# A recommendation head on eight cores: the bias in 1024-byte pieces, the projection weights loaded last, and a re-ordered handover between pooling and projection

## The chip, the cores and the metric

The kernel runs on all 8 cores of one Trainium2 chip. Each core takes 128 of the 1024 batch rows and works alone; nothing is exchanged. The time is the device time in microseconds (us) of the slowest core, as the median of the runs shown.

## The reference, cut to what matters

```
mask    = sequence_ids != 0                                  # (1024, 200)
seq_emb = where(mask, emb[clip(sequence_ids - 1, 0)], 0)     # emb is (12500, 512)
pooled  = seq_emb.sum(1) / max(mask.sum(1), 1)
user    = pooled @ W_rec.T + b_rec                           # (1024, 512)
retr    = emb[retrieved_indices].mean(1)                     # (1024, 512), 50 indices a row
gate    = sigmoid(concat([user, retr]) @ gate_W.T + gate_b)
fused   = gate * user + (1 - gate) * retr
logits  = fused @ proj_W.T + proj_b                          # (1024, 12500)
```

All data is float32.

## The kernel before, in words

**Counting.** No row is gathered. TensorE first makes, from one-hot codes of the ids, a table that says how often each of the 12500 items (98 tiles of 128 items) occurs in each batch row, once for the history and once for the retrieved items. Filler matmuls (`keep_busy`) stand ahead of it and between its groups.

**Pooling.** The embedding table then streams through the chip once, in 49 units of 512 KB (two tiles of 128 items x 512 columns each). For each unit u ScalarE rounds the raw floats to a high part (`split_high`, L362), VectorE subtracts it to get a low part (`split_low`, L547), VectorE and ScalarE turn counts into weights (`hist_weight`, L541, and `retr_weight`, L354), and TensorE adds 8 matmuls of 512 columns (`sum_part`, L665): history and retrieval, high and low, two tiles. High and low parts have four slots (`PARTS`), so `split_high(u)` waits until TensorE has finished unit u-4 (`unit_used`). In the last `TAIL` = 2 units TensorE does the history first; then it does the retrieval of unit 47, transposes `pooled` (L737), and does the retrieval of unit 48 while ScalarE copies the transposed `pooled`. VectorE makes `pooled` (L615) from the history sum, behind the low parts of the first two projection units.

**The middle.** 32 small matmuls for `user` (L745), 32 each for the two halves of the gate (L756, L762). ScalarE adds biases and applies the sigmoid (`gate`, L449). For each quarter o of the 512 columns VectorE multiplies and adds (L629, L630), rounds the mix to `mix_high` (L631) and subtracts to `mix_low` (L632); then it raises `mix_ready`, for which TensorE waits ahead of quarter o in block 0.

**Projection.** 25 blocks of 512 output columns (the last one 212). A block takes two units of projection weights, split into high and low as before, and 12 matmuls (L779 high*high, L780 high*low, L781 low*high). The bias is added by one matmul a block (L691), over three bf16 parts of the bias that lie in three rows of `bias_row`; such matmuls are issued four at a time, ahead of blocks 0, 2, 6, 10, 14 and 18, and one alone ahead of block 22 for block 24. ScalarE copies each block to `stage` and stores two blocks at a time.

**Transfers.** SyncE's queue issues all loads in the order of `load_order()`. Units go to 16 slots of `raw`, each free again once the low part of its last user is made; the first 8 projection units and then 8 of every 24 go to `raw_extra`, whose slots are free from the end of the counting. In the order before, one of those 8 is issued after every fourth embedding unit from unit 20 on. The bias travels apart: it is loaded as 125 rows of 100 floats, split into bf16 parts by VectorE at unit 16 (`split_bias`, L555 to L559), stored to a DRAM scratch by ScalarE's queue at unit 20 (375 pieces of 200 bytes, L368) and read back at unit 36 into `bias_row`.

Of the kernel before, what the change touches and what calls it, by code (L numbers as in the profile page):

```python
# [54 lines left out]
NCOL = 512  # L55
NBLK = -(-ITEMS // NCOL)
LAST_COLS = ITEMS - (NBLK - 1) * NCOL
BIAS_P, BIAS_N = 125, 100


QUARTERS = 4
# [7 lines left out]

RAW, EXTRA, PARTS = 16, 8, 4  # L70

TAIL = 2

COUNT_AT = 2
BIAS_STORE, BIAS_LOAD = 20, 36
# [5 lines left out]


STORES = [sum(i % STAGE == s for i in list(range(NBLK // 2)) + [NBLK // 2 - 1, NBLK // 2]) for s in range(STAGE)]
assert NBLK % QUARTERS == 1 and ROWS == P and TILE_IDS <= P and HI % 2 == 0 and BIAS_P * BIAS_N == ITEMS and TAIL < PARTS
assert SEQ < RETR_WEIGHT and TOPK < RETR_WEIGHT
assert 4 * EXTRA * 2 * HID <= 2 * G * ONEHOTS * 2 * (LO_WORDS + HI_WORDS)

EARLY = (2 * 2 * G * ONEHOTS * (LO_WORDS + HI_WORDS) + 2 * (LO_WORDS + SIDE * HI_WORDS + P + DUP * 2 * ROWS)
         + (2 * 4 + 5 * 2) * 2 * ROWS + 2 * HI * ROWS)
SPARE = EARLY - 4 * (EXTRA * 2 * HID + STAGE * 2 * NCOL + 2 * HID + 5 * KT * ROWS) - 2 * BIAS_COLS  # L90


def group_tables(g):
# [31 lines left out]

def load_order():


    order, w = [], E_UNITS
    for u in range(E_UNITS):  # L130
        order.append(u)
        if u == GATE_AFTER:
            order.append("gate")
        if u >= RAW + 4 and u % 4 == 0 and w < E_UNITS + EXTRA:
            order.append(w)
            w += 1
    return order + list(range(w, UNITS))


def build(nc, ids, emb, w_rec, b_rec, w_gate, b_gate, w_proj, b_proj, out):  # L140
    bias_dram = nc.dram_tensor("bias_dram", (3, ITEMS), BF16, kind="Internal").ap()
    with ExitStack() as ctx:
        def sb(name, shape, dt, stack=ctx):
            return stack.enter_context(nc.sbuf_tensor(name, shape, dt))

        def sem(name):
            return ctx.enter_context(nc.semaphore(name))
# [8 lines left out]
        brec_sb = sb("brec_sb", [P, KT], F32)  # L156
        bgate_sb = sb("bgate_sb", [P, KT], F32)
        bias_sb = sb("bias_sb", [P, BIAS_N], F32)
        bias_part = sb("bias_part", [P, 3, BIAS_N], BF16)
        row_i = sb("row_i", [P, 1], I32)  # L160
        is_hist = sb("is_hist", [P, 1], F32)
        is_retr = sb("is_retr", [P, 1], F32)
# [24 lines left out]
        with ExitStack() as later:  # L187
            raw_extra = sb("raw_extra", [P, EXTRA, 2 * HID], F32, later)
            bias_row = sb("bias_row", [P, BIAS_COLS], BF16, later)
            stage = sb("stage", [P, STAGE, 2 * NCOL], F32, later)  # L190
# [86 lines left out]
        mix_ready = sem("mix_ready")  # L277
        block_taken = sem("block_taken")

        block = ctx.enter_context(nc.Block())  # L280
# [38 lines left out]
        def _(act):  # L319
# [51 lines left out]
            def load_bias():  # L371
                act.wait_ge(bias_stored, 16)
                whole = bias_dram[:, 0:(NBLK - 1) * NCOL].rearrange("j (n c) -> j n c", c=NCOL)
                for r in range(QUARTERS):
                    act.dma_start(bias_row[QUARTER * r:QUARTER * r + 3, 0:NBLK // QUARTERS * NCOL],
                                  whole[:, r::QUARTERS, :]).then_inc(bias_loaded, 16)
                act.dma_start(bias_row[0:3, NBLK // QUARTERS * NCOL:], bias_dram[:, (NBLK - 1) * NCOL:])\
                    .then_inc(bias_loaded, 16)

            def take_logits(n):  # L380
                s, half = n // 2 % STAGE, n % 2
# [45 lines left out]


            split_high(E_UNITS)
            split_high(E_UNITS + 1)  # L430
            for half in range(2):
                act.wait_ge(pooled_turned, half + 1)
                nc.scalar.activation(pooled_t[:, 2 * half:2 * half + 2, :], pooled_turn[:, half, :, :],
# [4 lines left out]
            for o in range(KT):  # L438
# [3 lines left out]
                if o == 1:  # L442
                    act.wait_ge(retr_turned, 1)
                    nc.scalar.activation(retr_t[:, :, :], retr_turn, ACT.Copy).then_inc(retr_t_ready, 1)
            split_high(E_UNITS + 2)
            split_high(E_UNITS + 3)
            for o in range(KT):
                act.wait_ge(gate_done, o + 1)
                nc.scalar.activation(gate[:, o, :], gate_sum[o], ACT.Sigmoid,  # L449
                                     bias=bgate_sb[:, o:o + 1]).then_inc(gate_ready, 1)  # L450

            for n in range(NBLK):
                for w in (2 * n + PARTS, 2 * n + PARTS + 1):
# [12 lines left out]
        def _(dve):  # L466
# [77 lines left out]
            def split_low(u):  # L544

                dve.wait_ge(high_ready, u + 1)
                nc.vector.tensor_tensor(low[:, u % PARTS, 0:width(u)], raw_of(u)[:, 0:width(u)],  # L547
                                        high[:, u % PARTS, 0:width(u)].bitcast(F32), ALU.subtract)\
                    .then_inc(low_ready, 1)
# [56 lines left out]
                    split_bias()  # L606


            split_low(E_UNITS)
            split_low(E_UNITS + 1)  # L610
            dve.wait_ge(hist_done, 1)
            dve.wait_ge(length_ready, 1)
            for half in range(2):
                cols = slice(half * HID // 2, (half + 1) * HID // 2)
                nc.vector.tensor_scalar(pooled[:, cols], hist_sum[:, cols], recip[:, :], None, ALU.mult)\  # L615
                    .then_inc(pooled_ready, 1)
            dve.wait_ge(retr_t_ready, 1)
            for o in range(KT):
                dve.wait_ge(user_ready, o + 1)
                nc.vector.tensor_tensor(mix[:, o, :], user[:, o, :], retr_t[:, o, :], ALU.subtract)\  # L620
                    .then_inc(dve_step, 1)
            steps[0] += KT
            split_low(E_UNITS + 2)
            split_low(E_UNITS + 3)
            dve.wait_ge(dve_step, steps[0])
            for o in range(KT):

                dve.wait_ge(gate_ready, o + 1)
                then(nc.vector.tensor_tensor(mix[:, o, :], mix[:, o, :], gate[:, o, :], ALU.mult))  # L629
                then(nc.vector.tensor_tensor(mix[:, o, :], mix[:, o, :], retr_t[:, o, :], ALU.add))  # L630
                then(nc.vector.tensor_copy(mix_high[:, o, :], mix[:, o, :]))  # L631
                nc.vector.tensor_tensor(mix_low[:, o, :], mix[:, o, :], mix_high[:, o, :].bitcast(F32),  # L632
                                        ALU.subtract).then_inc(mix_ready, 1)
            for u in range(E_UNITS + PARTS, UNITS):
                split_low(u)

        @block.tensor
        def _(pe):
# [43 lines left out]

            def add_bias(first):

                for n in range(first, min(first + QUARTERS, NBLK)):
                    if n >= len(logits):

                        pe.wait_ge(block_taken, n - len(logits) + 1)
                    rows = slice(QUARTER * (n % QUARTERS), QUARTER * (n % QUARTERS) + 3)
                    col = n // QUARTERS * NCOL  # L690
                    nc.tensor.matmul(logits[n % 8][:, 0:block_cols(n)], ones[rows, :],  # L691
                                     bias_row[rows, col:col + block_cols(n)], start=True, stop=False)
# [74 lines left out]
            pe.wait_ge(bias_loaded, 16 * (QUARTERS + 1))  # L767
            add_bias(0)
            for n in range(NBLK):
                if n % QUARTERS == QUARTERS // 2:  # L770
                    add_bias(n + QUARTERS // 2)
                cols, to = block_cols(n), logits[n % 8][:, 0:block_cols(n)]
                for k in range(KT):
                    u, t = E_UNITS + (n * KT + k) // 2, k % 2
                    if n == 0:
                        pe.wait_ge(mix_ready, k + 1)
                    pe.wait_ge(low_ready, u + 1)
                    w_high, w_low = (part[:, u % PARTS, t * cols:(t + 1) * cols] for part in (high, low))
                    nc.tensor.matmul(to, mix_high[:, k, :], w_high, start=False, stop=False)  # L779
                    nc.tensor.matmul(to, mix_high[:, k, :], w_low, start=False, stop=False)  # L780
                    last = nc.tensor.matmul(to, mix_low[:, k, :], w_high, start=False, stop=k == KT - 1)  # L781
                    if t == 1:
                        last.then_inc(unit_used, 1)
# [45 lines left out]
```

## Time and profile before

| | us |
|---|---|
| device time, median of 3 runs (lowest, highest) | 205.51 (205.43, 206.35) |
| device time of the profiled execution | 206.41 |
| span of its slowest core, 1 (cores from 203.3 to 204.6) | 204.6 |
| TensorE busy in that span | 196.9 (96%) |
| VectorE, ScalarE busy | 161.0, 156.5 |
| granted TensorE clock | 1.000 (core 0: 0.998) |
| moved by DMA | 61.38 MB, mean 300 GB/s |
| an embedding unit from issue to landing, median of 49 | 19.0 |

The span runs from the first to the last instruction of a core. Stages on core 1, from its start: counting to 29 us, pooling to 118, the middle to 131.7, projection to 202. A busy share is an average over these stages. Matmuls overlap in the records (a record is longer than the distance to the next start), so TensorE's pace is read from starts.

### The profile page before, as it was taken

To read this page: it belongs to the slowest core of one execution; us is meant where nothing else is said; L and a number is where in the kernel's file an instruction comes from. 1 tells how busy PE (TensorE), PEld (TensorE's weight loads), DVE (VectorE), ACT (ScalarE), POOL (GpSimd) and SP (SyncE) were. 2 spreads that over 40 slices of the span, in tenths; PEclk is the share of its full clock that TensorE was granted. 3 is DMA by queue.
4 is the path that set the end of the run, shared out by engine and by line. 5 is a ranking of instruction groups with operands and counts; after the bars stand their busy time and mean duration, and the time that the engine had idled before them with its cause. 6 is when DMAs were issued, how large, how long until landed. Compare 5 with 4: busy or idle time off the path is not lost.

```text
span 204.6 us, 3013 instructions; the slowest of 8 cores (203.3 to 204.6 us)
## 1 busy us (share of the span) xinstructions
PE 196.9 (96%) x1125; PEld 157.2 (77%) x1125; DVE 161.0 (79%) x215; ACT 156.5 (76%) x212; POOL 1.4 (1%) x9
## 2 busy tenths in 40 slices
PE   7978899999999999999999989999999999999994
PEld 2367778788888888888888779878878787878874
DVE  4999987997897777787766826678878898787970
ACT  2899989978777777768757636278989898898961
POOL 2000000000000000000000000000000000000000
PEclk9999999999999999999999999999999999999999
DMA  3999999999999999999999999999999999999423
GB/s 82 325 305 295 352 313 311 338 336 325 320 353 305 266 272 282 321 299 329 343 297 311 335 360 318 332 342 314 364 298 300 323 320 306 297 324 369 182 111 124
DMA packets 17607, 61.38 MB, mean 300 GB/s; under 512 B 2672, under 2 KB 3256, under 8 KB 17336
## 3 DMA queue, kind: packets, MB, share of 16 engines
q1 hardware_dynamic: 15106, 54.63, 84.8%
q10 hardware_dynamic: 2486, 6.55, 8.1%
q8 instruction: 9, 0.15, 0.3%
q14 instruction: 6, 0.05, 0.1%
HBM read 54.70 MB, written 6.47 MB: 299 GB/s over the span
## 4 chain that ended last, share of the span: by engine, by line
PE 72%; DVE 13%; DMA 12%; ACT 1%; issue 1%; DVEq 0%; ACTq 0%
PE psum L665 30%; PE psum L779 12%; PE psum L781 11%; PE psum L780 11%; DMA raw<-emb 11%; DVE lo_word L517 4%; DVE hi_word L507 3%; DVE lo_word L533 2%; DVE low L547 2%; PE psum L762 2%; PE psum L756 2%; PE psum L745 2%; PE psum L654 2%; DMA raw_ids<-ids 1%; PE psum L691 1%; ACT high L362 1%
## 5 line engine op out<-in xcount | busy, mean ns | idle before, releaser
L362 ACT ACTIVATE high<-raw 128x1024 fp32r<-128x1024 f32 x81 | 85.8, 1059 | 25.1 <-PE psum L665 13.9
L547 DVE TENSOR_TENSOR low<-raw,high 128x1024 fp32r<-128x1024 f32 x81 | 99.0, 1222 | 7.5 <-ACT high L362 6.7
L665 PE MATMUL psum<-high,weight 128*128 128x512 f32 x196 | 53.0, 390 | 0.1
L665 PE MATMUL psum<-low,weight 128*128 128x512 f32 x196 | 52.7, 389 | 0.0
L665 PEld LDWEIGHTS psum<-high,weight 128*128 128x128 f32 x196 | 36.5, 188 | 8.0 <-ACT counts L331 0.6
L665 PEld LDWEIGHTS psum<-low,weight 128*128 128x128 f32 x196 | 36.8, 188 | 7.7
L779 PE MATMUL psum<-high,weight 128*128 128x512 f32 (+1 forms) x100 | 39.4, 394 | 0.0
L781 PE MATMUL psum<-high,weight 128*128 128x512 f32 (+1 forms) x100 | 38.6, 386 | 0.0
L780 PE MATMUL psum<-low,weight 128*128 128x512 f32 (+1 forms) x100 | 38.5, 385 | 0.0
L541 DVE CAST weight<-counts 128x256 fp32r<-128x256 uint8 x49 | 14.3, 292 | 16.3 <-ACT high L362 15.8
L547 DVE TENSOR_TENSOR low<-raw_extra,high 128x1024 fp32r<-128x1024 f32 (+1 forms) x18 | 20.6, 1155 | 4.4 <-ACT high L362 4.1
L779 PEld LDWEIGHTS psum<-high,weight 128*128 128x128 f32 x100 | 18.8, 188 | 5.2 <-issue 1.1
L781 PEld LDWEIGHTS psum<-high,weight 128*128 128x128 f32 x100 | 18.8, 188 | 3.9
L780 PEld LDWEIGHTS psum<-low,weight 128*128 128x128 f32 x100 | 18.8, 188 | 3.6
L362 ACT ACTIVATE high<-raw_extra 128x1024 fp32r<-128x1024 f32 (+1 forms) x18 | 17.8, 1000 | 4.7 <-PE psum L781 4.7
L354 ACT ACTIVATE weight<-counts 128x256 fp32r<-128x256 uint8 x48 | 19.2, 401 | 0.0
L654 PEld LDWEIGHTS psum<-hi_word,lo_word 125*128 125x128 fp8e5 x256 | 12.0, 97 | 5.3 <-DVE lo_word L533 5.0
L386 ACT ACTIVATE stage<-psum 128x512 f32<-128x512 f32 (+1 forms) x25 | 14.3, 571 | 2.3 <-PE psum L781 2.3
L654 PE MATMUL psum<-hi_word,lo_word 125*128 125x98 fp8e5 x256 | 13.0, 207 | 2.9 <-DVE lo_word L533 2.4
L696 PE MATMUL psum<-ones 128*128 128x512 bf16 x46 | 12.6, 428 | 1.2 <-POOL ones L310 1.2
L331 ACT ACTIVATE counts<-psum 128x784 uint16<-128x784 f32 (+1 forms) x16 | 10.4, 740 | 0.9 <-PE psum L654 0.9
L348 ACT ACTIVATE hi_word<-hi_word,word_shift,word_factor 128x2352 uint16<-128x2352 uint16 (+1 forms) x5 | 10.5, 2101 | 0.4 <-DVE hi_word L507 0.4
(67 smaller groups left out, 80.1 us busy)
## 6 DMA issues: line engine op xcount, KB each, us to landing
raw<-emb SPq DMA_DIRECT2D x49, 512.0 KB, 19.0
raw<-w_proj SPq DMA_DIRECT2D x32, 512.0 KB, 20.4
raw_extra<-w_proj SPq DMA_DIRECT2D x16, 512.0 KB, 19.5
logits<-stage ACTq DMA_DIRECT2D x11, 512.0 KB, 8.6
wgate_sb<-w_gate SPq DMA_DIRECT2D x1, 2048.0 KB, 19.6
wrec_sb<-w_rec SPq DMA_DIRECT2D x1, 1024.0 KB, 19.5
logits<-stage ACTq DMA_DIRECT2D x2, 256.0 KB, 2.2
raw_extra<-w_proj SPq DMA_DIRECT2D x2, 212.0 KB, 24.9
```

Source lines behind the costliest of these rows:

```text
L348: nc.scalar.activation(words, words, ACT.Relu, scale=word_factor[:, :], bias=word_shift[:, :])\
L354: nc.scalar.activation(weight[:, u % PARTS, :, 1, :], count_bytes[:, 2 * u:2 * u + 2, 1, :], ACT.Copy).then_inc(retr_weight_ready, 1)
L362: nc.scalar.activation(high[:, u % PARTS, 0:width(u)], raw_of(u)[:, 0:width(u)], ACT.Copy).then_inc(high_ready, 1)
L386: nc.scalar.activation(stage[:, s, half * NCOL:half * NCOL + block_cols(n)], logits[n % 8][:, 0:block_cols(n)], ACT.Copy).then_inc(block_t ...
L541: nc.vector.tensor_copy(weight[:, u % PARTS, :, 0, :], count_bytes[:, 2 * u:2 * u + 2, 0, :])\
L547: nc.vector.tensor_tensor(low[:, u % PARTS, 0:width(u)], raw_of(u)[:, 0:width(u)], high[:, u % PARTS, 0:width(u)].bitcast(F32), ALU.subtract)\
L654: last = nc.tensor.matmul(table[:, i % TABLE_SLOTS, j, 0:HI], lo_bytes[0:TILE_IDS, g % ONEHOTS, half * SIDE + r, :], hi_bytes[0:TILE_IDS, ...
L665: last = nc.tensor.matmul(to, weight[:, u % PARTS, t, which, :], part[:, u % PARTS, t * HID:(t + 1) * HID], start=tile == 0 and part is hi ...
L696: nc.tensor.matmul(hist_sum.rearrange("p (a b) -> p a b", b=P), ones[:, :], ones[:, :].unsqueeze(1).broadcast_to([P, HID // P, P]), start= ...
L779: nc.tensor.matmul(to, mix_high[:, k, :], w_high, start=False, stop=False)
L780: nc.tensor.matmul(to, mix_high[:, k, :], w_low, start=False, stop=False)
L781: last = nc.tensor.matmul(to, mix_low[:, k, :], w_high, start=False, stop=k == KT - 1)
```

## The change

It has five parts.

1. The bias is padded and handled as 25 rows of 512: loaded as 25 rows of 2048 bytes, split in five VectorE instructions of 25x512 (before 125x100), stored as 75 pieces of 1024 bytes. `bias_part` moves into memory that the one-hot codes used.
2. `load_order()` is plain: all 49 embedding units (with the gate and recurrent weights after the 16th, as before), then all projection units.
3. `TAIL` is 3: the retrieval of units 46 and 47 now stands between the end of the history and the transposes of `pooled`. VectorE makes `pooled` ahead of the low part of unit 49; of the first four projection units only one is split before the middle (two before), the low part of the fourth comes after the mix.
4. ScalarE rounds `mix_high` (`mix_top`), VectorE makes the low part of quarter o-1 after quarter o's sum (`mix_rest`), and TensorE waits for `mix_high` and `mix_low` apart.
5. Block 24's bias matmul joins the group ahead of block 18, which then has five.

```diff
-BIAS_P, BIAS_N = 125, 100
+BIAS_P, BIAS_N = NBLK, NCOL
-TAIL = 2
+TAIL = 3
 def load_order():
-    order, w = [], E_UNITS
-    for u in range(E_UNITS):
-        order.append(u)
-        if u == GATE_AFTER:
-            order.append("gate")
-        if u >= RAW + 4 and u % 4 == 0 and w < E_UNITS + EXTRA:
-            order.append(w)
-            w += 1
-    return order + list(range(w, UNITS))
+    units = list(range(UNITS))
+    return units[:GATE_AFTER + 1] + ["gate"] + units[GATE_AFTER + 1:]
...
+            def mix_top(o):
+                act.wait_ge(mix_whole, o + 1)
+                nc.scalar.activation(mix_high[:, o, :], mix[:, o, :], ACT.Copy).then_inc(mix_high_ready, 1)
...
             split_high(E_UNITS)
-            split_high(E_UNITS + 1)
             for half in range(2):
                 act.wait_ge(pooled_turned, half + 1)
...
-            split_high(E_UNITS + 2)
-            split_high(E_UNITS + 3)
+            for u in range(1, PARTS):
+                split_high(E_UNITS + u)
             for o in range(KT):
                 act.wait_ge(gate_done, o + 1)
                 nc.scalar.activation(gate[:, o, :], gate_sum[o], ACT.Sigmoid,
                                      bias=bgate_sb[:, o:o + 1]).then_inc(gate_ready, 1)
+                if o > 0:
+                    mix_top(o - 1)
+            mix_top(KT - 1)
...
-            split_low(E_UNITS)
-            split_low(E_UNITS + 1)
             dve.wait_ge(hist_done, 1)
...
                 nc.vector.tensor_scalar(pooled[:, cols], hist_sum[:, cols], recip[:, :], None, ALU.mult)\
                     .then_inc(pooled_ready, 1)
+            split_low(E_UNITS)
...
+            split_low(E_UNITS + 1)
             split_low(E_UNITS + 2)
-            split_low(E_UNITS + 3)
             dve.wait_ge(dve_step, steps[0])
+            def mix_rest(o):
+                dve.wait_ge(mix_high_ready, o + 1)
+                nc.vector.tensor_tensor(mix_low[:, o, :], mix[:, o, :], mix_high[:, o, :].bitcast(F32), ALU.subtract)\
+                    .then_inc(mix_low_ready, 1)
             for o in range(KT):
                 dve.wait_ge(gate_ready, o + 1)
                 then(nc.vector.tensor_tensor(mix[:, o, :], mix[:, o, :], gate[:, o, :], ALU.mult))
-                then(nc.vector.tensor_tensor(mix[:, o, :], mix[:, o, :], retr_t[:, o, :], ALU.add))
-                then(nc.vector.tensor_copy(mix_high[:, o, :], mix[:, o, :]))
-                nc.vector.tensor_tensor(mix_low[:, o, :], mix[:, o, :], mix_high[:, o, :].bitcast(F32),
-                                        ALU.subtract).then_inc(mix_ready, 1)
-            for u in range(E_UNITS + PARTS, UNITS):
+                nc.vector.tensor_tensor(mix[:, o, :], mix[:, o, :], retr_t[:, o, :], ALU.add).then_inc(mix_whole, 1)
+                if o > 0:
+                    mix_rest(o - 1)
+            mix_rest(KT - 1)
+            for u in range(E_UNITS + PARTS - 1, UNITS):
                 split_low(u)
...
-                for n in range(first, min(first + QUARTERS, NBLK)):
+                for n in range(first, NBLK if first + QUARTERS == NBLK - 1 else first + QUARTERS):
...
-                if n % QUARTERS == QUARTERS // 2:
+                if n % QUARTERS == QUARTERS // 2 and n + QUARTERS // 2 < NBLK - 1:
                     add_bias(n + QUARTERS // 2)
...
                     if n == 0:
-                        pe.wait_ge(mix_ready, k + 1)
+                        pe.wait_ge(mix_high_ready, k + 1)
                     pe.wait_ge(low_ready, u + 1)
...
+                    if n == 0:
+                        pe.wait_ge(mix_low_ready, k + 1)
                     last = nc.tensor.matmul(to, mix_low[:, k, :], w_high, start=False, stop=k == KT - 1)
```

## Rows read from the trace of the kernel before

**Rows 1.** Spans and granted clock of the cores (three of eight).

```profile
core 1: 204.6 us, clock 1.000
...
core 6: 204.5 us, clock 1.000
core 7: 204.6 us, clock 1.000
```

**Rows 2.** The chain in order of time, core 1: start, length, work.

```profile
38.59 50.90 PE psum L665 x224
```

**Rows 3.** Timeline of the end of pooling, core 1: start, length, engine, instruction, idle before.

```profile
113.33 1.06 ACT L362 ACTIVATE high<-raw 128x1024 fp32r<-128x1024 f32 x1 [0.75 <-DMA raw<-emb]
...
115.77 2.35 DVE L547 TENSOR_TENSOR low<-raw_extra,high 128x1024 fp32r<-128x1024 f32 x2
...
118.05 0.87 DVE L615 TENSOR_SCALAR pooled<-psum,recip 128x256 f32<-128x256 f32 x2
```

**Rows 4.** TensorE's timeline at the same place, core 1.

```profile
116.99 0.62 PE L665 MATMUL psum<-low,weight 128*128 128x512 f32 x2
118.58 0.72 PE L737 MATMUL psum<-ident,pooled 128*128 128x128 f32 x3 [0.96 <-DVE pooled L615]
```

**Rows 5.** TensorE's timeline at the same place, core 6.

```profile
116.83 0.61 PE L665 MATMUL psum<-low,weight 128*128 128x512 f32 x2
117.80 0.83 PE L737 MATMUL psum<-ident,pooled 128*128 128x128 f32 x4 [0.35 <-DVE pooled L615]
```

**Rows 6.** TensorE's timeline at the same place, core 7.

```profile
117.09 0.61 PE L665 MATMUL psum<-low,weight 128*128 128x512 f32 x2
117.86 0.83 PE L737 MATMUL psum<-ident,pooled 128*128 128x128 f32 x4
118.44 0.48 PE L665 MATMUL psum<-high,weight 128*128 128x512 f32 x1
```

**Rows 7.** Timeline of block 0's last quarter, core 1: weight load, then matmuls.

```profile
133.92 0.19 PEld L779 LDWEIGHTS psum<-high,weight 128*128 128x128 f32 x1 [0.26 <-DVE weight L632]
...
133.93 0.49 PE L779 MATMUL psum<-high,weight 128*128 128x512 f32 x1
134.26 0.40 PE L780 MATMUL psum<-low,weight 128*128 128x512 f32 x1
```

**Rows 8.** TensorE's timeline around a bias group of four, then around the single one.

```profile
183.03 0.39 PE L781 MATMUL psum<-high,weight 128*128 128x512 f32 x1
183.35 0.39 PE L691 MATMUL psum<-bias_row,ones 3*128 3x512 bf16 x4
...
184.01 0.40 PE L780 MATMUL psum<-low,weight 128*128 128x512 f32 x1
...
194.48 0.39 PE L781 MATMUL psum<-high,weight 128*128 128x512 f32 x1
...
195.33 0.39 PE L780 MATMUL psum<-low,weight 128*128 128x512 f32 x1
```

**Rows 9.** Groups by line and shape: count | busy us, mean ns | idle before.

```profile
L362 ACT ACTIVATE high<-raw 128x1024 fp32r<-128x1024 f32 x81 | 85.8, 1059 | 25.1 <-PE psum L665 13.9 <-DMA raw<-emb 5.5 <-PE psum L781 5.5
...
L449 ACT ACTIVATE gate<-psum,bgate_sb 128x128 f32<-128x128 f32 x4 | 1.5, 368 | 3.8 <-PE psum L762 3.8
...
L632 DVE TENSOR_TENSOR weight<-mix,weight 128x128 fp32r<-128x128 f32 x4 | 1.2, 292 | 0.1
...
L558 DVE TENSOR_TENSOR bias_sb<-bias_sb,bias_part 125x100 f32<-125x100 f32 x1 | 0.3, 262 | 0.0
...
L559 DVE CAST bias_part<-bias_sb 125x100 bf16<-125x100 f32 x1 | 0.2, 215 | 0.0
```

**Rows 10.** Stretches of core 1: busy of each engine, clock, DMA share, GB/s.

```profile
65.00:83.00 18.00, 18.00 (x81) 14.88 (x81) 14.25 (x20) 13.52 (x21) 0.00 (x0) 1.00 1.02 278
83.00:100.00 17.00, 17.00 (x77) 14.08 (x76) 12.79 (x19) 12.18 (x19) 0.00 (x0) 1.00 1.00 324
```

**Rows 11.** Who waited for whom, core 6, 188 to 204 us: total, times, longest.

```profile
ACT high L362 <- DMA raw<-w_proj: 1.3, 2, 0.8
```

More of the change, by code:

```diff
@@ L83 @@
 STORES = [sum(i % STAGE == s for i in list(range(NBLK // 2)) + [NBLK // 2 - 1, NBLK // 2]) for s in range(STAGE)]
-assert NBLK % QUARTERS == 1 and ROWS == P and TILE_IDS <= P and HI % 2 == 0 and BIAS_P * BIAS_N == ITEMS and TAIL < PARTS
+assert NBLK % QUARTERS == 1 and ROWS == P and TILE_IDS <= P and HI % 2 == 0 and TAIL < PARTS
 assert SEQ < RETR_WEIGHT and TOPK < RETR_WEIGHT
-assert 4 * EXTRA * 2 * HID <= 2 * G * ONEHOTS * 2 * (LO_WORDS + HI_WORDS)
+assert 4 * EXTRA * 2 * HID + 2 * (BIAS_COLS + 3 * BIAS_N) <= 2 * G * ONEHOTS * 2 * (LO_WORDS + HI_WORDS)
 EARLY = (2 * 2 * G * ONEHOTS * (LO_WORDS + HI_WORDS) + 2 * (LO_WORDS + SIDE * HI_WORDS + P + DUP * 2 * ROWS)
          + (2 * 4 + 5 * 2) * 2 * ROWS + 2 * HI * ROWS)
-SPARE = EARLY - 4 * (EXTRA * 2 * HID + STAGE * 2 * NCOL + 2 * HID + 5 * KT * ROWS) - 2 * BIAS_COLS
+SPARE = EARLY - 4 * (EXTRA * 2 * HID + STAGE * 2 * NCOL + 2 * HID + 5 * KT * ROWS) - 2 * (BIAS_COLS + 3 * BIAS_N)
 def group_tables(g):
@@ L126, in load_order @@
 def load_order():
-    order, w = [], E_UNITS
-    for u in range(E_UNITS):
-        order.append(u)
-        if u == GATE_AFTER:
-            order.append("gate")
-        if u >= RAW + 4 and u % 4 == 0 and w < E_UNITS + EXTRA:
-            order.append(w)
-            w += 1
-    return order + list(range(w, UNITS))
+    units = list(range(UNITS))
+    return units[:GATE_AFTER + 1] + ["gate"] + units[GATE_AFTER + 1:]
 def build(nc, ids, emb, w_rec, b_rec, w_gate, b_gate, w_proj, b_proj, out):
-    bias_dram = nc.dram_tensor("bias_dram", (3, ITEMS), BF16, kind="Internal").ap()
+    bias_dram = nc.dram_tensor("bias_dram", (3, BIAS_P * BIAS_N), BF16, kind="Internal").ap()
     with ExitStack() as ctx:
@@ L158, in build @@
         bias_sb = sb("bias_sb", [P, BIAS_N], F32)
-        bias_part = sb("bias_part", [P, 3, BIAS_N], BF16)
         row_i = sb("row_i", [P, 1], I32)
@@ L189, in build @@
             bias_row = sb("bias_row", [P, BIAS_COLS], BF16, later)
+            bias_part = sb("bias_part", [P, 3, BIAS_N], BF16, later)
             stage = sb("stage", [P, STAGE, 2 * NCOL], F32, later)
@@ L276, in build @@
         gate_ready = sem("gate_ready")
-        mix_ready = sem("mix_ready")
+        mix_whole = sem("mix_whole")
+        mix_high_ready = sem("mix_high_ready")
+        mix_low_ready = sem("mix_low_ready")
         block_taken = sem("block_taken")
@@ L376, in load_bias @@
                                   whole[:, r::QUARTERS, :]).then_inc(bias_loaded, 16)
-                act.dma_start(bias_row[0:3, NBLK // QUARTERS * NCOL:], bias_dram[:, (NBLK - 1) * NCOL:])\
+                act.dma_start(bias_row[0:3, NBLK // QUARTERS * NCOL:], bias_dram[:, (NBLK - 1) * NCOL:ITEMS])\
                     .then_inc(bias_loaded, 16)
+            def mix_top(o):
+                act.wait_ge(mix_whole, o + 1)
+                nc.scalar.activation(mix_high[:, o, :], mix[:, o, :], ACT.Copy).then_inc(mix_high_ready, 1)
             def take_logits(n):
@@ L814 @@
         w_proj[2 * n:2 * n + 2, :, :2 * cols] = w_t[..., n * NCOL:n * NCOL + cols].reshape(2, P, 2 * cols)
+    b_proj = np.zeros((BIAS_P, BIAS_N), x["L0_rec_proj_b"].dtype)
+    b_proj.reshape(-1)[:ITEMS] = x["L0_rec_proj_b"]
     shared = {
@@ L818 @@
         "b_gate": np.ascontiguousarray(x["L0_rec_gate_b"].reshape(KT, P).T), "w_proj": w_proj,
-        "b_proj": np.ascontiguousarray(x["L0_rec_proj_b"].reshape(BIAS_P, BIAS_N)),
+        "b_proj": b_proj,
     }
```

## The prediction, as it was written before the run

> **What bounds the kernel now.** I read the spans first: eight equal cores at the full granted clock, 203.3 to 204.6 us, cores 1, 6 and 7 within 0.2 us of one another [rows 1]. So only what all of the late cores gain counts. Then the table of busy times: TensorE works 196.9 of 204.6 us. The chain in order of time shows what that is: from 38.6 us on, 224 matmuls in 50.90 us, 0.2272 us from start to start, without a break [rows 2]. ScalarE's high parts wait for TensorE before all else (13.9 + 5.5 of 25.1 us of idle time, [rows 9]). A change can therefore pay only where TensorE itself stands still, or by taking matmuls away. I looked for those places, and found three.
>
> **The handover (parts 2 and 3 of the change).** On core 1 the last two pooling matmuls start at 116.99 us, the transposes at 118.58 [rows 4]. Without a wait they would start after two steps of 0.2272 and a change of operand kind, which costs 0.09: in [rows 8] the first bias matmul comes 183.35 - 183.03 = 0.32 us after the block's last instead of 0.23. So 116.99 + 0.55 = 117.54 would be free, and TensorE loses 1.04 us. The same on core 6: 117.80 - (116.83 + 0.55) = 0.42 [rows 5]; on core 7: 117.86 - (117.09 + 0.55) = 0.22 [rows 6]. The cause is in [rows 3]: `pooled` (0.87 us for both halves) starts the moment VectorE has finished the low parts of units 49 and 50 (115.77 + 2.35 = 118.12; overlapping records), though the history was complete before. And those were late because ScalarE got unit 48 only from the DMA (0.75 us idle before the high part at 113.33). Inside the four transposes another 0.07 is lost: 0.58 us from their first start to the next pooling matmul [rows 6], for the second half of `pooled`.
>
> After the change `pooled` waits for nothing but the history. With `TAIL` 3 the history ends one unit share, 4 x 0.2272 = 0.91 us, earlier, and 8 matmuls = 1.82 us stand between it and the transposes. `pooled` needs 0.87 plus two handshakes of 0.1 (its first half ends at 118.05 + 0.44, the transposes start 0.09 later, [rows 3, 4]); both halves are there with 0.7 us to spare. The cover would go if the low part of unit 48 came late: TensorE needs it 0.91 us earlier than now. Undisturbed, ScalarE starts on unit 48 when unit 44 is used; on core 1 that is 28 matmuls before the end of the last two of [rows 4], 117.44 - 28 x 0.2272 = 111.1 us. High part 1.06 [rows 9], weights about 0.3, low part 1.2 (half of 2.35, [rows 3]) make 113.7; the history comes to it at about 115.1. That holds if the DMA delivers unit 48 by 111, 2.3 us ahead of now. Dropping eight 512 KB units from in front of it does that: 4.19 MB at the 324 GB/s of the undisturbed stretch [rows 10] is 13 us of transfer moved behind it. I take the whole loss away: 1.04 + 0.07 on core 1, 0.42 + 0.07 on core 6, 0.22 + 0.07 on core 7. Bounds: 0 and 1.11.
>
> What queues behind: the low part of unit 49 now stands behind `pooled` and ahead of the mix's subtractions, where VectorE has idle time. ScalarE makes three high parts (3.2 us, [rows 9]) instead of two after `user`; it ends about when the first gate quarter is done, as TensorE's 64 gate matmuls (7 us) cover it. Cost taken: 0; if that cover fails, up to one high part, 1.06.
>
> **The mix (part 4).** The last quarter's weight load waited 0.26 us for `mix_low` (L632), but the matmuls show less: 133.93 to 134.26 is 0.33 instead of 0.227, so 0.10 us lost [rows 7]. After the change VectorE has three operations of 0.29 a quarter instead of four, and the rounding takes ScalarE about 0.37 (the sigmoid of the same shape, [rows 9]) in the gap it has between two gates. Following the quarters with 0.1 for each handshake, `mix_high` of quarter 3 is ready 0.8 us and `mix_low` 0.9 us ahead of use. Gain 0.10. Bounds: a loss of 4 x 0.1 if each new handshake were exposed, a gain of 0.26. The low part of unit 52 now follows the mix, some 1.2 us ahead of its use; nothing.
>
> **The bias group (part 5).** From the last matmul of a block to the second of the next a group of four costs 184.01 - 183.03 - 2 x 0.2272 = 0.53, the single one 195.33 - 194.48 - 0.45 = 0.40 [rows 8]. The single one goes; a fifth member costs (0.53 - 0.40) / 3 = 0.04, or 0.09 if it runs at its 212 columns' length. Gain 0.32. Bounds 0.25 and 0.40. It needs block 16 copied out before block 18, which ScalarE has long done.
>
> **The bias's way (part 1).** VectorE's five instructions grow from 100 to 512 elements: casts 0.215, subtractions 0.262 now [rows 9], at most half a 1024-element subtraction (1.2 us, [rows 3]) each then, so 0.3 to 1.8 us more around 56 us. The four slots let the splits run three units, 5.4 us, ahead of TensorE, high and low part take 2.3 of it, so some 3 us of lead cover that. Cost 0; uncovered it would be the 1.8. The transfer matters more. While the 375 pieces are stored, the core's DMA gets 278 GB/s instead of 324 [rows 10]: 18 x (1 - 278/324) = 2.6 us of supply lost. If that goes by pieces (75 are left), 2.1 us come back; if by bytes, nothing does. The nearer row is the first: 200-byte pieces are all that distinguishes that stretch. On TensorE's path it brings 0, since TensorE does not wait for loads there, but it is what keeps the projection's loads ahead of an earlier TensorE.
>
> The Trainium skill (DMA: Bandwidth & Descriptors, "Why a DMA increments its semaphore by 16 and not by 1") says that a copy is spread over the largest number up to 16 that divides the outer sizes. By that 125 rows went over 5 of 16 engines, 75 pieces each, and 25 rows still go over 5, with 15 each: the spreading doesn't improve, only the number. By it the dip would last a fifth of its 18 us; no row here shows the engines.
>
> **Loads last (part 2), the risk.** The total is the same and the queue is never idle in the rows, DMA share 1.0 in both stretches [rows 10]. If the queue ran empty in pooling, because only 16 slots feed it, the eight deferred units would be missing at the end. Slots come free 16 units x 1.82 = 29 us ahead of use and a load takes 19.0 us to land (the page's median for them), so I expect no gap. Later, the slots of units 74 to 76 wait for the low parts of 50 to 52, and that of 52 now comes after the mix, at about 134 us instead of ahead of it; a dozen loads issued before stand in front, which keep the engines busy for more than that, and these three are used after 160 us. Cost 0.
>
> **The sum.** Core 1: 1.04 + 0.07 + 0.10 + 0.32 = 1.53; core 6: 0.42 + 0.49 = 0.91; core 7: 0.22 + 0.49 = 0.71. New spans: 203.1, 203.6, 203.9. The slowest was 204.6, so the profiled execution gains 0.7: 206.41 becomes 205.7. The runs shown have a median 0.9 below it; which core is the last changes from run to run, so I take the mean of the two that would be left behind, 0.81: 205.51 - 0.8 = 204.7.
>
> **Rivals.** *A, the slowest core gains it all.* If the last core is as a rule the one whose unit 48 came late, as core 1 here, the gain is 1.0 to 1.6: 204.2. For: `pooled` stood behind low parts that the DMA delayed, and late cores are late by it. Against: core 7, just as late, lost only 0.22. *B, nothing.* The ends differ by the final store's landing, or the earlier hist needs low 48 too soon and TensorE waits there instead (within the 0.9 us by which it is due earlier): gain 0 to 0.4, 205.3. *C, slower: projection loads late in blocks 23 and 24.* On core 6 ScalarE already waited twice for them, 0.8 us at most, [rows 11]. Its splits run three units of 6 x 0.2272 ahead, 4.1 us, of which they take 2.4; so some 0.9 us of lead is left. TensorE comes 0.9 earlier there. Let the net supply lost be L (what pooling leaves unused, less what the bias returns). The earlier start uses the lead up, so core 6 ends at 204.5 - 0.9 + L; from L = 1.0 us the kernel is slower than now. Eight units are 13 us of transfer; should 2.2 of it be lost, 204.5 - 0.9 + 2.2 = 205.8, 1.2 above the slowest now: 206.7. For: the deferral and [rows 11]; against: DMA share and the returned 2.1.
>
> **Numbers.** Forecast (gain 0.4 to 1.0) 0.45, A 0.30, B 0.17, C 0.08. A measurement of this kernel tells 0.5%, 1.03 us, from no change. A lies beyond 1.03 in nearly all cases and the forecast in a few, so faster is 0.36; C is slower, 0.08; the rest, 0.56, is the same. The range takes in A and B and a little of C: 203.8 to 206.0; the forecast's own is 204.5 to 205.1.
>
> **What would show it.** Right: the transposes start 0.55 us after the start of the last two pooling matmuls on every core, with no idle time by `pooled`; no high part of units 41 to 48 waits for the DMA; one bias group of five; the distance from 133.9's pair is 0.227; the 278 GB/s dip shrinks to a few us. Wrong: TensorE idle before the history part of unit 48, a load that ends a wait of ScalarE after 185 us and a break in TensorE's starts there, or a DMA share below 0.9 between 45 and 85 us.

## The result, and the profile after

The changed kernel takes 204.83 us (median of 8 runs, 204.51 to 205.02), the kernel before, over 8 runs, 206.05 (205.43 to 207.47). The ratio is 0.9929, with a 95% interval of 0.9904 to 0.9954: a gain of 1.46 us by the ratio, 1.22 by the medians. The absolute time was foretold as 204.7, but that owes something to luck: the median of before was 205.51 over three runs and 206.05 over eight, and the gain was foretold as 0.8. In some executions the cores of a die ran at a lower granted clock and took longer: the ratios leave these out, while a median or a highest time can hold them.

The spans of the changed kernel, in the profiled execution (204.86 us):

```profile
core 1: 202.7 us, clock 1.000
...
core 4: 203.1 us, clock 0.998
core 5: 202.9 us, clock 1.000
...
core 7: 202.2 us, clock 1.000
```

These are the spans to set against [rows 1]. The cores still differ, by 0.9 us. But what differs now is when the first pooling matmul starts (28.4 to 29.2 us) and how long the end after the last matmul takes. In between the eight cores do the same thing at the same pace. The same two groups of TensorE on core 7, before and then after: columns are count, duration (min/median/max in ns), first and last start.

```profile
L665 PE MATMUL psum<-high,weight x196: 389/389/481, 29.3 to 118.8; 128*128 128x512 f32 x196
...
L779 PE MATMUL psum<-high,weight x100: 258/389/499, 131.0 to 200.9; 128*128 128x512 f32 x96, 128*128 128x212 f32 x4
```

```profile
L673 PE MATMUL psum<-high,weight x196: 389/389/476, 28.4 to 117.3; 128*128 128x512 f32 x196
...
L788 PE MATMUL psum<-high,weight x100: 258/389/501, 129.6 to 199.0; 128*128 128x512 f32 x96, 128*128 128x212 f32 x4
```

From the first pooling matmul to the first of the projection it was 101.7 us and is 101.2. From there to the projection's very last matmul (L781, after L792), which starts 0.2 us behind the last one shown here, it was 70.07 and is 69.56. I call the stretch from the first pooling matmul's start to that last matmul's start *the path*. It was 171.7 to 172.6 us, different from core to core; it is 170.72 to 170.75 on all eight. So core 1, the worst, gained 1.9 us, and cores 3 and 7, the least late, 1.0.

The handover on core 7, TensorE's timeline, to be set against [rows 6]:

```profile
116.20 0.62 PE L673 MATMUL psum<-low,weight 128*128 128x512 f32 x2
116.66 0.60 PE L746 MATMUL psum<-ident,pooled 128*128 128x128 f32 x4
117.02 0.71 PE L673 MATMUL psum<-high,weight 128*128 128x512 f32 x2
```

From the pair's start to the transposes it was 0.77 us and is 0.46; from the transposes to the next pooling matmul it was 0.58 and is 0.36. VectorE's side of it (columns as in [rows 3]):

```profile
111.88 1.22 DVE L549 TENSOR_TENSOR low<-raw,high 128x1024 fp32r<-128x1024 f32 x1
115.05 0.88 DVE L615 TENSOR_SCALAR pooled<-psum,recip 128x256 f32<-128x256 f32 x2 [1.95 <-PE psum L673]
115.84 1.22 DVE L549 TENSOR_TENSOR low<-raw_extra,high 128x1024 fp32r<-128x1024 f32 x1
```

`pooled` now waits for TensorE's history and for nothing else. It is ready 0.7 us ahead of the transposes. The low part of unit 48 (the first of the three rows) is made 1.95 us before `pooled` starts, so unit 48 did not become late either.

The other two places, core 7's last quarter of block 0 (against [rows 7]) and core 1's bias group of five (against [rows 8]):

```profile
132.03 0.39 PE L789 MATMUL psum<-low,weight 128*128 128x512 f32 x1
132.25 0.39 PE L792 MATMUL psum<-high,weight 128*128 128x512 f32 x1
132.48 0.39 PE L788 MATMUL psum<-high,weight 128*128 128x512 f32 x1
```

```profile
181.50 0.39 PE L792 MATMUL psum<-high,weight 128*128 128x512 f32 x1
181.82 0.48 PE L700 MATMUL psum<-bias_row,ones 3*128 3x512 bf16 x5
182.23 0.50 PE L788 MATMUL psum<-high,weight 128*128 128x512 f32 x1
182.56 0.39 PE L789 MATMUL psum<-low,weight 128*128 128x512 f32 x1
```

There is no 0.33 us step left around 132 (the steps are 0.22 and 0.23); and the group of five costs 182.56 - 181.50 - 0.45 = 0.61 us where a group of four cost 0.53.

Last, the DMA of core 1 (columns as in [rows 10]):

```profile
65.00:83.00 18.00, 18.00 (x81) 14.90 (x80) 14.38 (x21) 13.52 (x21) 0.00 (x0) 1.00 1.00 335
83.00:100.00 17.00, 17.00 (x77) 14.08 (x76) 13.07 (x20) 12.88 (x20) 0.00 (x0) 1.00 0.99 335
```

The 278 GB/s of the first stretch are 335.

### The profile page after: what moved, and what is told of

The parts are those of the page before. It is cut to its first block, busy times and chain, and to the rows that moved or that the text cites. A ratio compares the mean times of both kernels' runs of the same rounds, so it can differ in the third digit from the quotient of the medians.

```text
span 203.1 us, 3013 instructions; the slowest of 8 cores (202.2 to 203.1 us)
## 1 busy us (share of the span) xinstructions
PE 195.6 (96%) x1125; PEld 157.3 (77%) x1125; DVE 161.5 (80%) x211; ACT 157.4 (78%) x216; POOL 1.4 (1%) x9
## 4 chain that ended last, share of the span: by engine, by line
PE 86%; DVE 10%; DMA 1%; issue 0%; ACT 0%; DVEq 0%
PE psum L673 44%; PE psum L788 12%; PE psum L792 11%; PE psum L789 11%; DVE lo_word L519 4%; DVE hi_word L509 3%; DVE lo_word L535 2%; PE psum L765 2%; PE psum L771 2%; PE psum L754 2%; PE psum L662 2%; DMA raw_ids<-ids 1%; PE psum L700 1%; PE psum L705 0%; DVE hi_word L528 0%
## 5 line engine op out<-in xcount | busy, mean ns | idle before, releaser
L792 PE MATMUL psum<-high,weight 128*128 128x512 f32 (+1 forms) x100 | 38.6, 386 | 0.0
L792 PEld LDWEIGHTS psum<-high,weight 128*128 128x128 f32 x100 | 18.8, 188 | 3.8
```

## The experiments

**First question: what made the handover cost 0.77 us on one core and 1.6 on another?** Four kernels, on one chip. The kernel before took 207.63 us there (23 runs, 206.31 to 209.12), 1.6 more than in the first comparison. The changed kernel itself did not run on this chip.

*Loads last, alone.* The kernel before with

```diff
-    order, w = [], E_UNITS
-    for u in range(E_UNITS):
...
-    return order + list(range(w, UNITS))
+    units = list(range(UNITS))
+    return units[:GATE_AFTER + 1] + ["gate"] + units[GATE_AFTER + 1:]
```

> The kernel before with only the new order of loads (projection weights after all embedding units). Theory H (the handover is lost in VectorE's order: pooled stands behind the low parts of units 49 and 50, and the loads only add lateness to that): no high part of units 41 to 48 waits for the DMA, the transposes start 0.74 to 0.80 us after the last pooling pair's first start on every core (before: 0.77 to 1.59), because unit 50's high part still waits for unit 46; from the first pooling matmul to the last matmul 171.7 to 171.8 us on all cores (before 171.7 to 172.6). Time 0.2 to 0.8 below before. Rival D (the late loads are the whole loss): the transposes start 0.55 or less after that start and the time falls by 1.0 or more. Rival C (loads last starve the projection): slower than before.

Measured: ratio 0.9940 (0.9908 to 0.9971), that is 1.2 us, more than the 0.2 to 0.8 expected. The path is 171.76 to 171.80 us on all cores, and from the last pooling pair's start to the transposes it is 0.76 or 0.77 on all. Core 1's waits between 90 and 118 us (total, times, longest):

```profile
ACT high L354 <- PE psum L657: 6.9, 14, 0.8
DVE weight L533 <- ACT high L354: 5.0, 12, 0.7
DVE low L539 <- ACT high L354: 1.0, 2, 0.6
```

No wait for the DMA is left (the group of [rows 9] had 5.5 us of them), and core 1's handover is core 7's. So lateness of the loads explains all that differed between cores. The 0.76 that every core still pays is not the loads' (against D), and no projection load held TensorE up (against C); that it is VectorE's order, theory H, the next kernel shows. The gain in time was larger than expected because the kernel before lost more to late loads on this chip: over its 23 runs the slowest core's span has a median of 205.8 us, with loads last 204.4.

*The handover, alone.*

```diff
-TAIL = 2
+TAIL = 3
...
-            split_low(E_UNITS)
-            split_low(E_UNITS + 1)
             dve.wait_ge(hist_done, 1)
...
+            split_low(E_UNITS)
             dve.wait_ge(retr_t_ready, 1)
...
```

and the other high and low parts of the first four projection units placed as in the changed kernel.

> The kernel before with only TAIL 3 and the new places of the low and high parts around pooled; loads, bias and mix as before. Theory H: the transposes no longer wait for pooled; where unit 48 lands late TensorE waits for its low part instead, up to 0.8 us, once, ahead of the last history matmuls; first pooling to last matmul 171.2 to 171.9, time 0.4 to 0.8 below before. Rival D: all of the lateness only moves to unit 48's low part, nothing gained (0 to 0.2). Rival N (the handover isn't what bounds): no change.

Measured: ratio 0.9943 (0.9908 to 0.9977), 1.2 us, again more than the 0.4 to 0.8 expected. Cores 0, 4 and 5 of the profiled execution have a path of 171.25 to 171.27 us, so where no load was late the edit by itself is worth 0.53 us. On the others TensorE waited for late units instead, on core 3 much longer than I had expected: its path is 176.3 us. The profiled execution was one of the long ones of this kernel, 209.46 us at the full granted clock against a median of 206.19. Its waits between 100 and 120 us:

```profile
ACT high L362 <- DMA raw<-emb: 7.2, 7, 3.4
DVE weight L540 <- ACT high L362: 6.6, 7, 3.3
PEld psum L663 <- ACT high L362: 3.8, 3, 2.6
```

In the profile of the kernel before TensorE never stood still in pooling. This shows that it can: one load there came 3.4 us late. How often that happens isn't shown, as no other execution of this kernel was profiled.

*Everything but loads last.* The changed kernel with the old `load_order()`.

> The changed kernel with the old, interleaved order of loads. Theory H: 0 to 0.6 us slower than the changed kernel; with the bias in 75 pieces the DMA has some 2 us more supply, so units 45 to 48 land about when they are wanted and TensorE waits 0 to 0.4 us ahead of unit 48's history. Ratio to before 0.993 to 0.996. Rival D: most of the gain is gone, 0.8 to 1.2 slower than the changed kernel.

Measured: ratio 0.9880 (0.9837 to 0.9923), outside the 0.993 to 0.996 expected, as the kernel before was slow here; median 205.05 us. The path is 170.71 to 170.75 on all cores, the changed kernel's. Core 3 was the only one with more than 0.3 us of waits for embedding units (1.4 us, at most 1.1), and TensorE saw nothing of them. So with the bias in large pieces the old order of loads does as well, in pooling and in the projection (69.56 us on every core, or 0.01 more).

*The low part ahead of `pooled`.* The changed kernel with

```diff
+            split_low(E_UNITS)
             dve.wait_ge(hist_done, 1)
...
-            split_low(E_UNITS)
             dve.wait_ge(retr_t_ready, 1)
```

> The changed kernel with one line moved back: the low part of unit 49 again ahead of pooled. Theory H: VectorE starts it when ScalarE's high part of unit 49 is done (about 114.3), 1.22 us, so it ends near 115.6, about when the history ends (115.7): pooled starts at most 0.2 late and TensorE's two retrieval units (1.82 us) cover it; no change against the changed kernel (0 to 0.1 us). Rival V (the place of pooled in VectorE's order is what matters, not the cover): 0.3 or more slower, with idle time ahead of the transposes.

Measured: ratio 0.9876 (0.9834 to 0.9917), median 205.06 us, path 170.72 to 170.76. Core 7, VectorE:

```profile
113.44 1.23 DVE L549 TENSOR_TENSOR low<-raw_extra,high 128x1024 fp32r<-128x1024 f32 x1 [0.39 <-ACT high L357]
115.00 0.88 DVE L616 TENSOR_SCALAR pooled<-psum,recip 128x256 f32<-128x256 f32 x2 [0.34 <-PE psum L673]
```

It is done 0.34 us before the history. So what had held `pooled` up was the second low part, unit 50's, whose slot is free only when unit 46 is used. In the kernel before, on core 7, ScalarE waits for that slot, VectorE for ScalarE, and `pooled` starts at 117.32:

```profile
115.08 1.06 ACT L362 ACTIVATE high<-raw_extra 128x1024 fp32r<-128x1024 f32 x1 [0.75 <-PE psum L665]
116.18 1.23 DVE L547 TENSOR_TENSOR low<-raw_extra,high 128x1024 fp32r<-128x1024 f32 x1 [0.59 <-ACT high L362]
```

**Second question: what do the bias's pieces do, and does the second unit in front of the transposes do anything?** Four kernels, on a second chip (the kernel before: 207.03 us). The changed kernel did not run there; its nearest are the last two of the four.

*The old bias pieces.* The changed kernel with

```diff
-BIAS_P, BIAS_N = NBLK, NCOL
+BIAS_P, BIAS_N = 125, 100
```

> The changed kernel with the bias again as 125 rows of 100 (375 pieces of 200 bytes on the way to DRAM). Theory S (two edits each give the DMA enough lead; either one suffices): the stretch from 65 to 83 us falls back from about 335 to some 280 GB/s, unit 48 lands near 99 to 101 us instead of 95 to 98, still 10 ahead of its use; the last loads of the projection lose about 2 us of their lead; TensorE's path from the first pooling matmul to its last stays at 170.7 us. Same time as the changed kernel within 0.3. Rival: the bias's pieces are the gain, 0.5 or more slower.

Measured: 205.75 us (204.75 to 211.08), ratio 0.9955 (0.9923 to 0.9987). That is some 0.5 us more than the last two kernels below, though the intervals of the ratios overlap. The expectation of an unchanged path failed, and so did "either one suffices". The embedding units were early, as expected. It was the other end that broke: in the profiled execution (207.64 us, among the longest of this kernel) the path was 173.2 and 171.8 us on cores 2 and 3. Core 2, waits between 188 and 203 us, and then TensorE's timeline:

```profile
ACT high L357 <- DMA raw<-w_proj: 4.0, 4, 2.7
PEld psum L788 <- DVE low L549: 2.9, 3, 1.6
```

```profile
196.40 0.50 PE L788 MATMUL psum<-high,weight 128*128 128x512 f32 x1 [1.19 <-DVE low L549]
```

This is rival C of the prediction, in the place it named, though it took only part of the gain: the kernel was not slower than the one before. In the changed kernel that view of core 4, its slowest, holds no wait for a load, and the last two kernels below, on this same chip but with 1024-byte pieces, have one path on all eight cores. The small pieces cost about the same supply in either order of loads (from 65 to 83 us the cores moved 275 GB/s on average in the kernel before, 282 in this one); which end pays differs. In the profile of *the handover, alone*, with the old order, it was the embedding units; here, with loads last, it is the projection's.

*128 rows.* As above with `BIAS_P, BIAS_N = 128, 100`.

> The changed kernel with the bias as 128 rows of 100: 384 pieces of 200 bytes, as many and as small as before, but 128 rows. If the dip goes by the number or size of the pieces, 65 to 83 us shows some 280 GB/s again, for 17 us. If it goes by how the rows are spread over DMA engines (125 and 25 rows over five of sixteen, 128 over all: the Trainium skill, DMA: Bandwidth & Descriptors, on how many engines a DMA uses), the pieces are through in some 5 to 6 us and the stretch shows 315 to 335. The time on TensorE's path is 170.7 us by both.

Measured: 206.79 us, ratio 0.9980 (0.9949 to 1.0012). Stretches of core 2, first with 125 rows, then with 128:

```profile
65.00:74.00 9.00, 9.00 (x41) 7.46 (x40) 7.08 (x11) 6.76 (x11) 0.00 (x0) 1.00 1.02 301
74.00:83.00 9.00, 9.00 (x42) 7.45 (x41) 7.07 (x11) 6.76 (x11) 0.00 (x0) 1.00 1.01 262
```

```profile
65.00:74.00 9.00, 9.00 (x41) 7.44 (x41) 7.14 (x10) 6.76 (x12) 0.00 (x0) 1.00 0.97 215
74.00:83.00 9.00, 9.00 (x42) 7.44 (x41) 7.13 (x10) 6.76 (x11) 0.00 (x0) 1.00 0.99 340
```

Half of each guess holds. The dip is half as long, so the spreading does change. The Trainium skill (DMA: Bandwidth & Descriptors, "Why a DMA increments its semaphore by 16 and not by 1") lets more engines take part when the outer size is 128, and the trace agrees in direction: the pieces took about 9 us, where the estimate from that page was 5 to 6. But the dip is twice as deep. Over both stretches core 2 moved on average 282 GB/s with 125 rows and 278 with 128: the supply lost is the same. The mean of all eight cores is 282 or 283 with either. The projection's loads were late again, on four cores (core 7: TensorE idle 1.81 us ahead of one matmul), and the interval of the ratio takes in no gain at all. Spreading the small pieces out saved nothing.

*TAIL 2.* The changed kernel with `TAIL = 2`.

> The changed kernel with TAIL 2: one unit's retrieval (0.91 us) in front of the transposes instead of two. Theory H2: in the changed kernel pooled starts 0.43 us after the last history matmul's start, its halves are ready 0.53 later and 0.43 later again, so the first pair of transposes could start 0.96 after that matmul and the second 1.39; one unit's cover (1.14) hides the first and all but 0.1 of the second. First pooling to first projection matmul 101.2 to 101.5 us (changed kernel 101.18): 0 to 0.3 slower. Rival T (the second unit is what brings the gain): back to 101.7, 0.5 slower.

Measured: ratio 0.9906 (0.9873 to 0.9939); 101.22 to 101.26 us from the first pooling to the first projection matmul, against 101.16 to 101.19 in the changed kernel. Core 7:

```profile
116.88 0.62 PE L673 MATMUL psum<-low,weight 128*128 128x512 f32 x2
117.34 0.66 PE L746 MATMUL psum<-ident,pooled 128*128 128x128 f32 x4
117.75 0.71 PE L673 MATMUL psum<-high,weight 128*128 128x512 f32 x2
```

Only the transposes themselves take 0.06 us longer, for the second half of `pooled`. So of the two retrieval units that now stand in front of the transposes the second is worth 0.06 us, and `TAIL` 3 is hardly what brings the 0.53: the place of `pooled` ahead of unit 50's low part is.

*The bias in sixes.* An attempt at more: the changed kernel with

```diff
+BIAS_AT = {2: (4, 9), 8: (9, 15), 14: (15, 21), 20: (21, NBLK)}
...
-                if n % QUARTERS == QUARTERS // 2 and n + QUARTERS // 2 < NBLK - 1:
-                    add_bias(n + QUARTERS // 2)
+                if n in BIAS_AT:
+                    add_bias(*BIAS_AT[n])
```

> The changed kernel with the bias matmuls of blocks 4 to 24 in groups of 5, 6, 6 and 4 (ahead of blocks 2, 8, 14, 20) instead of 4, 4, 4, 4 and 5. A group costs 0.44 us for its two changes of operand kind and the first four members, which lie in four row quarters, share 0.09; a fifth adds 0.08. So one group fewer saves 0.52 and three longer ones add 0.08 to 0.17 each: first to last projection matmul 69.56 less 0.05 to 0.3, and nothing else moves. Rival: block n+6 then waits for ScalarE's copy of block n-2, and TensorE stands still at the group: slower.

Measured: 205.19 us, ratio 0.9904 (0.9874 to 0.9935). The projection's stretch is 69.48 us on every core, 0.08 less than the changed kernel's 69.56 (first to last matmul). It has the shortest path of all, by too little to be told in the time.

**Third question: is it the number of pieces or their size, and what does supply alone bring?** Four kernels on a third chip (the kernel before: 206.02 us).

*The bias's pieces, alone.* The kernel before with 25 rows of 512.

> The kernel before with only the bias in 25 rows of 512 (75 pieces of 1024 bytes). Theory S (the 375 small pieces cost 2.5 us of supply, and that is what makes unit 48, and in some executions loads of the projection, late): the 65 to 83 us stretch shows 320 to 335 GB/s, units 45 to 48 land 1 to 4 us before they are wanted on most cores, so the handover costs 0.76 us ahead of the transposes on nearly all cores and the path from first pooling matmul to last is 171.7 to 171.9. Ratio to before 0.993 to 0.997, much as with loads last alone (0.994). Rival (supply is of no matter to the time, all gain sits in TensorE's own order): ratio 0.998 to 1.002.

Measured: 205.81 us (12 runs, 205.59 to 206.01), ratio 0.9988 (0.9973 to 1.0003). The trace is as foretold: 326 GB/s on core 1 from 65 to 83 us, path 171.75 to 171.80 on all cores, 0.76 from the last pair to the transposes. The ratio isn't: it lies in the interval of the rival, that supply doesn't matter to the time. On this chip the kernel before had little lateness to lose. At the full clock its runs lie between 205.59 and 207.13, most of them below 206.1, and the slowest core's span has a median of 204.2 us, against 205.8 and 205.2 on the other two chips (204.05 with this edit). So what the supply is worth in time depends on the chip. The edit takes away the upper end of the runs and leaves the lower.

*150 pieces of 512 bytes.* The changed kernel with `BIAS_P, BIAS_N = 50, 256`.

> The changed kernel with the bias as 50 rows of 256: 150 pieces of 512 bytes, twice as many and half as long. If the loss of supply goes by the number of pieces (375 cost some 2.5 us), 150 cost 1.0: 65 to 83 us shows 305 to 312 GB/s as the mean of the cores, where the changed kernel shows 333. If it goes by short pieces as such, and 512 bytes is not short, the stretch shows 325 or more. Time: as the changed kernel by both, 170.7 us on TensorE's path.

Measured: ratio 0.9943 (0.9919 to 0.9968). Core 5, whose path is 170.74 us (the granted clock is 1.00 on all eight cores in this stage):

```profile
65.00:74.00 9.00, 9.00 (x41) 7.48 (x40) 7.07 (x11) 6.75 (x11) 0.00 (x0) 1.00 0.98 331
74.00:83.00 9.00, 9.00 (x41) 7.44 (x41) 7.07 (x11) 6.75 (x11) 0.00 (x0) 1.00 0.99 316
```

The pieces are through within the first of the two stretches, and that shows 331 (the changed kernel's core 5 has 336). Over both stretches the mean of the eight cores is 330, the changed kernel's 333; in proportion to the number it should have been 305 to 312. So the cost doesn't follow the number of pieces, and it is gone at 512 bytes. The Trainium skill (DMA: Bandwidth & Descriptors, "Specifications") draws the line for full rate at 512 bytes. The trace agrees as far as it goes: the runs have 200 on the one side and 512 and 1024 on the other, and nothing between.

*The mix, alone.* The kernel before with `mix_top` and `mix_rest`, one execution only.

> The kernel before with only ScalarE rounding the mix and the split waits for its high and low part. Expected: the start-to-start distance at block 0's last quarter falls from 0.33 to 0.23 us, block 1 starts 0.10 to 0.14 us earlier behind block 0's start, and all later blocks keep their distances; first to last projection matmul 70.05 becomes 69.93. Rival: the new handshakes cost as much as they save, 70.05.

Measured: first to last projection matmul 69.92 to 69.93 us on all eight cores instead of 70.03 to 70.07. The edit is worth 0.12 us, and its new handshakes cost nothing.

*The changed kernel again.*

> The changed kernel itself, on the same chip as the three runs beside it, so that they can be set against it: 170.7 us from the first pooling matmul to the last on all cores, ratio to before 0.988 to 0.993.

Measured: ratio 0.9945 (0.9924 to 0.9967); path 170.72 to 170.76 us on all cores. The path is as expected; the ratio lies outside the 0.988 to 0.993 expected. On this chip the gain is about 1.1 us, little more than the 1.04 that the path gained on a core without late loads.

## Why the prediction was right, and where not

**TensorE's path is the time: right.** Every gain that the trace has is a gap or a matmul taken out of that path, and 1.0 us of it is the same on every core.

**The handover: right in cause, undersized.** Taken for core 7 were 0.22 + 0.07 = 0.29 us; measured, 0.31 + 0.22 = 0.53, and 0.53 again when the edit stood alone. The term that failed is the undisturbed distance: I allowed 0.55 us from the pair to the transposes, with 0.09 for the change of operand kind, read off the bias matmuls in [rows 8], and of the 0.58 us from the first transpose to the next pooling matmul I left 0.51, taking a step of 0.16 us between transposes for their own pace. Neither is a floor: with `pooled` ready the distance from the pair is 0.46, two plain steps, and the four transposes, 0.11 apart, take 0.36 with the next matmul. The floor of a stretch can't be read from a place where it waits, nor from another pair of kinds. The 0.32 us step to a bias matmul is still there after the change (181.50 to 181.82): it is what that pair of kinds costs, and no measure for the step to a transpose.

**Unit 48 in time: right** (loaded and split 1.95 us before `pooled`). That the lateness was the loads' is shown by loads last alone.

**The mix: right,** 0.10 taken, 0.12 alone. **The bias group: 0.32 taken, 0.37 to 0.39 measured** (69.93 to 69.56 is all that remains beside the mix). The group of five cost 0.08 more than one of four, near the upper of my two values. The single one cost more than the two steps I looked at: in the kernel with the mix alone all of block 22 behind it runs slower, 2.87 us to the next block instead of 2.72. That makes up for it.

**The bias's way: the step that missed.** I priced it at nothing on TensorE's path "since TensorE does not wait for loads there". It doesn't in that profile; it did in the run with the old pieces, for up to 2.5 us on one core, and some 0.5 us in the median time. The kernel before was 1.0 and 1.6 us slower on two of the chips than in the first comparison. On the slower of the two, loads last alone brought the slowest core's span from 205.8 to 204.4 us, so most of that was late loads; no profile of the kernel before from there shows which. My own sentence that the edit "keeps the projection's loads ahead of an earlier TensorE" had the mechanism and did not carry it into the sum. The 2.1 us that I let come back because 75 pieces are left was about the right size for the wrong reason: 150 pieces of 512 bytes cost almost nothing, so the cost doesn't go by pieces.

**Loads last: right that it costs nothing,** with the bias in large pieces, and by the trace it then brings nothing either. With small pieces and TensorE a microsecond earlier C is real; with small pieces alone (loads last alone, on another chip) no projection load held TensorE up in the profile. There the order by itself brought 0.6%, as embedding units had come late.

**The sum.** Fixed terms taken 0.71, measured 1.04 (171.78 to 170.74 us: 0.53 + 0.12 + 0.39). For lateness I added 0.1, by the mean of cores 6 and 7. Measured, 1.22 to 1.46 in all; that leaves 0.2 to 0.4 for lateness in the first comparison and about 0.1 on the last chip, less than the interval of the first ratio (0.9 to 2.0 us) can tell. The gain lies in rival A's interval (1.0 to 1.6), not in the forecast's own (0.4 to 1.0). A's reason, that the last core is one with late loads, holds at most for that smaller part; 0.33 us more than I took is in the fixed terms, most of it the undersized handover. The range held the time, and the absolute forecast of 204.7 came out because a starting value 0.5 us too low and a gain 0.4 to 0.7 too small cancelled.

## What to carry to other kernels

Where several cores run one program and the slowest sets the time, compare the same stretch on all of them: what is equal is structure, what differs is supply, and the two need different edits. Before pricing a gap, find the same pair of instructions where nothing is waited for; a step next to a wait isn't a floor. An edit that only gives transfers more lead shows no gain in a profile in which nothing was late, and yet it can set the upper end of the runs, so read the consumer's waits for the DMA near the end as well as the idle time of the engine that bounds.

## What the runs showed of the hardware that I had not expected

- 375 stores to DRAM of 200 bytes, 75 KB in all, take nearly 3 us of supply from a core that loads at some 330 GB/s: 18 us at about 278. 384 of them over 128 rows take as much in half the time, at 215 to 247. 150 stores of 512 bytes or 75 of 1024 show no such dip.
- The kernel before took 206.0, 207.0 and 207.6 us on three chips at the full clock. The kernels with 1024-byte pieces and the new handover took 204.8 to 205.3 wherever they ran.
- Four transposes in a row start 0.11 us apart (116.66 to the next kind at 117.02 for all four) when their data is ready, as against 0.16 and 0.23 in the kernel before, where they wait for it.
